# A Mamba block with an MoE stack: a front of eight single items, and ScalarE instructions of 1024 columns in the scan stage

**Trace summary.** The page is one execution under the profiler, slowest core; times in us unless marked ns, Lnnn a source line. Parts: engine busy times, 40 slices in busy tenths (PEclk is TensorE's granted clock), DMA queues, the critical chain, the costliest instruction groups (busy, mean ns, idle before and its releaser), DMA issues. The chain is left out here.

```text
span 2463.1 us, 52382 instructions
## 1 busy us (share of the span) xinstructions
PE 2165.1 (88%) x16672; PEld 1292.0 (52%) x16672; DVE 2088.7 (85%) x2997; ACT 1557.6 (63%) x2746; POOL 1206.6 (49%) x570
## 2 busy tenths in 40 slices
PE   4452899999999999999999993799899999999987
PEld 2221233333333333333333332788899989988886
DVE  7575799999999999999999993777877787777776
ACT  4553898888888888888888880334343434434332
POOL 3324356656566565665656652444444444454442
PEclk7675799999999999999999996899999999999998
DMA  4677221212212122122221214000100020000000
GB/s 119 188 215 215 54 45 39 42 41 44 45 38 42 42 43 45 37 42 43 42 45 37 42 34 142 1 1 0 35 1 0 0 69 1 0 1 1 9 9 17
DMA packets 355467, 114.88 MB, mean 47 GB/s; under 512 B 283001, under 2 KB 346113, under 8 KB 355137
## 3 DMA queue, kind: packets, MB, share of 16 engines
q1 hardware_dynamic: 350640, 110.79, 18.5%
q10 hardware_dynamic: 4752, 3.15, 0.4%
HBM read 67.98 MB, written 45.88 MB: 46 GB/s over the span
## 5 line engine op out<-in xcount | busy, mean ns | idle before, releaser
L1352 DVE TENSOR_TENSOR_SCAN arena<-behind 128x1040 f32<-128x1040 f32 x512 | 1185.8, 2354 | 36.2 <-ACT behind L876 30.7
L931 ACT ACTIVATE arena<-PS,arena 128x512 f32<-128x512 f32 x512 | 348.4, 689 | 544.7 <-PE PS L1118 543.8
L866 ACT ACTIVATE behind<-PS 128x512 f32<-128x512 f32 x1024 | 557.3, 597 | 135.2 <-DVE arena L1352 117.6
L876 ACT ACTIVATE behind<-PS 128x512 f32<-128x512 f32 x1024 | 585.7, 638 | 1.9 <-PE PS L1023 1.9
L1039 PE MATMUL PS<-arena 128*32 128x128 f32 x8192 | 565.6, 406 | 4.0 <-DVE arena L1352 3.9
L1130 PE MATMUL PS<-arena 128*128 128x128 f32 x4096 | 484.1, 278 | 23.7 <-DVE arena L1502 23.7
L1130 PEld LDWEIGHTS PS<-arena 128*128 128x128 f32 x4096 | 480.8, 195 | 34.8 <-DVE arena L1502 22.7
L1023 PE MATMUL PS<-arena 96*128 96x512 bf16 x1024 | 389.5, 392 | 53.5 <-ACT behind L876 3.6
L1118 PE MATMUL PS<-parts_xh,parts_w 128*128 128x512 f32 x1536 | 390.0, 407 | 25.3 <-DVE parts_w L1378 14.9
L1012 PE MATMUL PS<-arena,Ast 96*128 96x512 bf16 x1024 | 322.9, 389 | 35.6 <-DMA arena<-dl_d 33.0
L676 POOL COPY behind<-carry 128x64 f32<-128x64 f32 x128 | 262.9, 2055 | 184.5 <-DVE arena L1352 163.2
(11 more groups left out here) (116 smaller groups left out, 1437.9 us busy)
## 6 DMA issues: line engine op xcount, KB each, us to landing
dl_d<-arena SPq DMA_DIRECT2D x48, 256.0 KB, 3.3
du_d<-arena SPq DMA_DIRECT2D x48, 256.0 KB, 3.5
arena<-dl_d SPq DMA_DIRECT2D x512, 24.0 KB
arena<-b_d SPq DMA_DIRECT2D x64, 192.0 KB
arena<-du_d SPq DMA_DIRECT2D x512, 24.0 KB
b_d<-arena SPq DMA_DIRECT2D x48, 128.0 KB, 2.1
u_d<-arena SPq DMA_DIRECT2D x8, 512.0 KB, 5.1
sz_d<-arena SPq DMA_DIRECT2D x8, 512.0 KB, 5.6
```

The lines of the kernel that those rows point to most:

```text
L866: nc.scalar.activation(seg(dA[:, half])[:, j * GI:(j + 1) * GI, 1:], PS[:, j, :].rearrange("p (i t) -> p i t", t=TC), ACT.Exp).then_inc(ex ...
L876: nc.scalar.activation(seg(dB[:, G_])[:, :, 1 + OCT * oct_:1 + OCT * (oct_ + 1)], PS[:, 2 + oct_ % 2, :].rearrange("p (t d) -> p d t", d=G ...
L931: nc.scalar.activation(hT[:, e % 2, c], PS[:, HIDDEN[(GT * e + c) % 3], :], ACT.Gelu, bias=bias1[:, lp, e * GT + c:e * GT + c + 1]).then_i ...
L1352: nc.vector.tensor_tensor_scan(hb[kk][:, q * QD * SEG:(q + 1) * QD * SEG], dA[:, q % 2], dB[:, G_, lo:lo + QD * SEG], 0.0, ALU.mult, ALU.a ...
```

**Old kernel.**

| what | value |
|---|---|
| time, median of 3 | 2464.47 us |
| the profiled execution's own time | 2464.83 us |
| its span in the profile | 2463.1 us |
| VectorE (DVE) busy | 2088.7 us (85%) |
| TensorE (PE) matmul busy | 2165.1 us (88%) |
| ScalarE (ACT) busy | 1557.6 us (63%) |
| GpSimd (POOL) busy | 1206.6 us (49%) |
| first scan starts | 261.1 us |
| last scan starts | 1484.5 us |

**Reference program.**

```python
# x: (4, 1024, 128); d_inner 256, d_state 64, dt_rank 8, conv of 4 taps
xi, z = split(layernorm(x) @ W_in)
u = silu(causal_conv(xi) + conv_b)
dt_r, Bm, Cm = split(u @ W_xproj)               # 8, 64, 64
delta = softplus(dt_r @ W_dt + b_dt)
h_t = h_{t-1} * exp(delta_t * A) + (delta_t * u_t) * B_t
y_t = sum_n(h_t * C_t)
y = (y + u * D) * silu(z)
x = layernorm(2 * x + y @ W_out)
x = layernorm(x + moe(x))     # 4 layers, 4 experts, top 2, hidden 512
```

**Change tried.** The front becomes a loop over eight items, one tile each, where the engines' programs interleave steps of item k with steps of items k-1 and k+2. The loads of x run up to three items ahead of the stores. The tiles of the front are placed anew, so that the first tile of the scan stage is free, cleared and loaded from item 4 on. All clears are GpSimd's, and `a_end` goes. The last item's parts are finished beside the first scans. In the scan stage one exponential and one copy of 1024 columns each take the place of two of 512, and TensorE's matmuls wait and signal by pairs. The new helpers `load_x`, `store_parts`, `take_xnT`, `take_xi`, `first_part_delta`, `first_part_du`, `second_part`, `turn_x`, `inner`, `gate_of`, `turn_du`, `input_moments`, `input_norm`, `convolve`, `steps` and `remainder` hold the steps of before, each for one item.

```diff
+            def load_x(k):
+                it, bb = k // 2, k % 2
+                if k > 1:
+                    sp.wait_ge(a_xn, k - 1)
+                sp.dma_start(xt[bb], x[it // 2 * 2 + bb, it % 2 * TT:(it % 2 + 1) * TT, :]
+                             .rearrange("(s p) h -> p s h", p=P)).then_inc(a_x[bb], 16)
+
+            def store_parts(k):
+                it, bb = k // 2, k % 2
+                sp.wait_ge(a_p2, k + 1)
+                for p in range(PAIRS):
+                    src = part[bb][X_PART[p]]
+                    sp.dma_start(dl_d[it, bb, p].rearrange("(h p) t -> p h t", p=P),
+                                 src[:, 0].rearrange("p (h t) -> p h t", t=TT)).then_inc(a_rows[bb], 16)
+                    sp.dma_start(du_d[it, bb, p].rearrange("(k p) d -> p k d", p=P),
+                                 src[:, 1].rearrange("p (k d) -> p k d", d=DI)).then_inc(a_rows[bb], 16)
+
+            load_x(0)
+            load_x(1)
...
-            sp.wait_ge(a_end, 4)
-            sp.wait_ge(a_rows[0], ROW_STORES * BP)
-            sp.wait_ge(a_stored[0], A_STORES * BP)
-            sp.wait_ge(a_stored[1], A_STORES * BP + 16)
-            sp.wait_ge(a_ast, 32)
-            for kk in range(NBLK):
-                sp.wait_ge(cleared[kk], 2)
-                load_args(0, 0, kk)
-                load_products(0, 0, kk)
-                if kk == 0:
+            for k in range(ITEMS):
...
+            for k in range(ITEMS):
+                it, bb = k // 2, k % 2
+                if 1 <= k < ITEMS - 3:
+                    load_x(k + 3)
+                sp.wait_ge(a_sz, k + 1)
+                sp.wait_ge(a_u, k + 1)
+                for dram, s in ((u_d, u_s), (sz_d, sz_s)):
+                    sp.dma_start(dram[it, bb].rearrange("(h p) t -> p h t", p=P), s[bb]).then_inc(a_stored[bb], 16)
+                if k == 4:
+
+                    sp.wait_ge(clear_d[0], 1)
+                    for i in range(2):
+                        sp.wait_ge(a_rows[i], ROW_STORES)
+                    load_args(0, 0, 0)
+                if k == LAST:
+                    sp.wait_ge(clear_u[0], 1)
+                    load_products(0, 0, 0)
+                sp.wait_ge(a_bc, k + 1)
+                sp.dma_start(c_d[it, bb], bc_t[bb][0:N]).then_inc(c_stored[bb], 16)
+                if k == LAST:
+                    sp.wait_ge(clear_d[1], 1)
+                    load_args(0, 0, 1)
+                    sp.wait_ge(clear_u[1], 1)
+                    load_products(0, 0, 1)
+                    for i in range(2):
+                        sp.wait_ge(c_stored[i], 16)
                     load_c(0, 0)
-            sp.wait_ge(a_rows[1], ROW_STORES * BP + 16)
+                if k > 0:
+                    store_parts(k - 1)
+                sp.wait_ge(a_blo, k + 1)
+                for p in range(PAIRS):
+                    sp.dma_start(b_d[it, :, bb, p, :].rearrange("(k p) n -> p k n", p=P),
+                                 b_part[bb][W_PART[p]].rearrange("p k b n -> p k (b n)")).then_inc(a_rows[bb], 16)
+            store_parts(LAST)
+            for i in range(2):
+                sp.wait_ge(a_rows[i], ROW_STORES * NIT)
+                sp.wait_ge(a_stored[i], A_STORES * NIT)
+                sp.wait_ge(c_stored[i], 16 * NIT)
...
+            def last_part(k):
+
+                pool.wait_ge(a_p1, k + 1)
+                nc.gpsimd.tensor_tensor(part[k % 2][2], rest[k % 2], part[k % 2][1], ALU.subtract).then_inc(a_p2, 1)
+
+            for k in range(ITEMS):
+                bb = k % 2
+                if k < ITEMS - 2:
+                    rsqrt(rs_a[:, bb], a_var, a_rs, k + 3)
+                if k == 1:
+
+                    pool.wait_ge(a_ast, 16)
+                    nc.gpsimd.memset(words(rhs_d[0]), 0.0).then_inc(clear_d[0], 1)
+                if k == LAST:
+                    pool.wait_ge(a_zp, ITEMS)
+                    pool.wait_ge(a_stored[0], A_STORES * NIT)
+                    nc.gpsimd.memset(words(rhs_u[0]), 0.0).then_inc(clear_u[0], 1)
+
+                    pool.wait_ge(a_conv, ITEMS)
+                    pool.wait_ge(a_stored[1], A_STORES * NIT)
+                    nc.gpsimd.memset(words(rhs_d[1]), 0.0).then_inc(clear_d[1], 1)
+
+                    pool.wait_ge(a_u, ITEMS)
+                    pool.wait_ge(a_delta, LAST)
+                    nc.gpsimd.memset(words(rhs_u[1]), 0.0).then_inc(clear_u[1], 1)
+                if k > 0:
+                    last_part(k - 1)
+
+                pool.wait_ge(a_brest, k + 1)
+                nc.gpsimd.tensor_copy(b_part[bb][1][:, :, bb, :], b_rest[bb]).then_inc(a_bmid, 1)
+                pool.wait_ge(a_bmid, k + 1)
+                nc.gpsimd.tensor_tensor(b_part[bb][2][:, :, bb, :], b_rest[bb], b_part[bb][1][:, :, bb, :],
+                                        ALU.subtract).then_inc(a_blo, 1)
...
+                if not held(blk):
+                    pool.wait_ge(a_du, ITEMS)
+                    pool.wait_ge(a_blo, ITEMS)
                 slots(2 * blk + 1, c, pair, kk, 1)
+                if not held(blk):
+                    last_part(LAST)
+                    pool.wait_ge(a_rows[0], ROW_STORES * NIT)
+                    nc.gpsimd.memset(cd, 0.0).then_inc(prepared, 1)
+                    pool.wait_ge(prepared, 2)
...
+            for k in range(2):
+                take_xnT(k)
+                take_xi(k)
+            for k in range(ITEMS):
+                bb = k % 2
+                if k > 1:
+                    act.wait_ge(a_stored[bb], A_STORES * (k // 2))
+                act.wait_ge(a_zp, k + 1)
+                nc.scalar.activation(sz_s[bb], PS[:, 4 * bb + 2:4 * bb + 4, :], ACT.Silu).then_inc(a_sz, 1)
+                act.wait_ge(a_conv, k + 1)
+                if k > 1:
+                    act.wait_ge(a_du, k - 1)
+                for h in range(HALVES):
+                    last = nc.scalar.activation(u_s[bb][:, h], conv[bb][:, h], ACT.Silu, bias=chan_s[:, h, KC:KC + 1])
+                last.then_inc(a_u, 1)
+                if 0 < k < LAST:
+                    take_xi(k + 1)
+                if k > 0:
+                    first_part_delta(k - 1)
+                act.wait_ge(a_dtp, k + 1)
+                nc.scalar.activation(dtr_s[bb][N:N + R, :], PS[N:N + R, 4 * bb, :], ACT.Identity).then_inc(a_dtr, 1)
+                if k > 0:
+                    first_part_du(k - 1)
+
+                if k > 1:
+                    act.wait_ge(a_p2, k - 1)
+                act.wait_ge(a_v, k + 1)
+                for h in range(HALVES):
+                    last = nc.scalar.activation(mag[bb][:, h], PS[:, 4 * bb + 2 + h, :], ACT.Abs,
+                                                bias=chan_s[:, h, KC + 1:KC + 2])
+                last.then_inc(a_mag, 1)
+                act.wait_ge(a_mag, 2 * k + 1)
+                nc.scalar.activation(mag[bb], mag[bb], ACT.Exp, scale=-1.0).then_inc(a_mag, 1)
+                if k > 0:
+                    second_part(k - 1)
+                act.wait_ge(a_onep, k + 1)
+                nc.scalar.activation(lg[bb], one_p[bb], ACT.Ln).then_inc(a_ln, 1)
+                if k < ITEMS - 2:
+                    take_xnT(k + 2)
...
             def exponent(s, half):
 
                 if held(s - 1):
 
                     act.wait_ge(scan_done, s - 1)
-                for j in range(2):
-                    act.wait_ge(arg_ready, 2 * s + j + 1)
-                    nc.scalar.activation(seg(dA[:, half])[:, j * GI:(j + 1) * GI, 1:],
-                                         PS[:, j, :].rearrange("p (i t) -> p i t", t=TC), ACT.Exp
-                                         ).then_inc(exp_done, 1)
-
-            def take_products(group, G_, oct_):
-
-                if oct_ == 0 and held(group - 1):
+                act.wait_ge(arg_ready, s + 1)
+                nc.scalar.activation(seg(dA[:, half])[:, :, 1:],
+                                     PS[:, 0:2, :].rearrange("p j (i t) -> p (j i) t", t=TC), ACT.Exp
+                                     ).then_inc(exp_done, 1)
+
+            def take_products(group, G_, r):
+
+                if r == 0 and held(group - 1):
 
                     act.wait_ge(scan_done, QPG * (group - 1))
-                act.wait_ge(dbp, group * NOCT + oct_ + 1)
-                nc.scalar.activation(seg(dB[:, G_])[:, :, 1 + OCT * oct_:1 + OCT * (oct_ + 1)],
-                                     PS[:, 2 + oct_ % 2, :].rearrange("p (t d) -> p d t", d=GD), ACT.Identity
+                act.wait_ge(dbp, group * QPG + r + 1)
+                nc.scalar.activation(seg(dB[:, G_])[:, :, 1 + 2 * OCT * r:1 + 2 * OCT * (r + 1)],
+                                     PS[:, 2:4, :].rearrange("p o (t d) -> p d (o t)", d=GD), ACT.Identity
                                      ).then_inc(evac_done, 1)
...
+                    if q == 0 and not held(blk):
+                        second_part(LAST)
+                        act.wait_ge(a_blo, ITEMS)
                     if not (last and G_ == 1):
```

(178 more changed lines are left out.)

446 lines of the change are left out of this document (162 added, 284 removed).

**Estimate beforehand.** The prediction took waiting to bound the front and VectorE, busy 789 of 800 us, the scans, with the layers behind untouched. Sum: 2464.5 - 60 + 4 = 2408 us, range 2384 to 2434 in 8 of 10 cases.

**After the run.** The kernel now needs 1.8% less time.

The changed kernel takes 2420.47 us (median of 4 runs, 2418.47 to 2422.54) against 2464.36 us before: ratio 0.982, 95% interval 0.9807 to 0.9832, or 43.9 us less. The profiled execution has a span of 2417.7 us.

A forecast was written before the change was run, and what follows sets the result against it.

The forecast's parts named there:

- The front is bound by waiting, and items that overlap shorten it.: Front: waits, not an engine, set its time; overlapping items fill them, so the first scan starts 60 us earlier.
- An item takes 20 to 21 us, estimated from the engines' work and the chain of one item.: Front loop: 20 to 21 us an item, with VectorE's own work about 18 us and one chain kept in each item.
- Eight items from 16 us end at 180 us, and the first scan comes 20 us later.: End of front: eight items end about 180; last step size, GpSimd's clears and first products add some 20; first scan near 200.
- 4 us given back in the first blocks, for waits beside the last stores.: First scan blocks: the last stores run beside the first block, and waits there cost 4 us.
- Zero net from ScalarE's longer instructions in the scans.: Scan stage: fewer, longer ScalarE instructions bring at most about 10 us, but TensorE's pairs wait longer; zero net.
- The rival: Scan stage: each scan waits 0.12 us, 512 scans cost 61 us, kernel ends near 2470 us; chance of slower 0.04.

**Why the prediction came out as it did.**

The main cause of the 43.9 us: the first scan starts 50.3 us earlier, at 210.8 instead of 261.1 us, and the largest part of that is the end of the front. VectorE's last front step ahead of the scans ended at 222.5 us before and at 204.6 after, 17.9 us earlier; 2.3 of those are the last item's remainder (two subtractions that prepare its second bf16 part), which now runs among the scans. The gap from there to the first scan fell from 38.6 to 6.2 us, which is 32.4 of the 50.3. With only the loads of the first tiles put back behind the stores, the changed kernel took 2450.9 us, so about two thirds of the gain hang on them. But they can't be had alone. The overlap of items and the new placing of the tiles let clears and loads run beside the last item's work: in the kernel before, with its passes of two tiles, loading ahead of the last stores, together with shorter clears, gained only 4 us. The new front without the longer ScalarE instructions took 2423.4 us (ratio 0.9831, interval 0.9815 to 0.9848, against 0.982), so the gain is the front's.

- *The front is bound by waiting, and items that overlap shorten it.* Right. VectorE's share rose from 70% to 86% of the loop, though some 15 of those 127 us are instructions that stand still beside GpSimd.
- *An item takes 20 to 21 us, estimated from the engines' work and the chain of one item.* This step failed; it is the term that was mis-sized. The first two took 20.0 and 20.7 us, the next five 23.5 to 24.0, on average 22.8. The estimate left out that VectorE and GpSimd keep each other waiting: GpSimd's subtraction for the third bf16 part, 3.8 to 4.1 us long, fell on the filter's first multiplies, and VectorE lost 2.8 to 3.1 us in each of six items. Within the changed kernel that is as long as the step from 20.7 to 23.7 us. With the subtraction cut to 32 of its 2048 columns the filter's multiplies took 1.0 us in every item, the first scan came 10.3 us earlier and the kernel took 2405.7 us; with it moved behind the filter the wait fell on the step size, and the kernel took 2438.0 us. But taking the wait away did not bring 20.7 back: four items then took 23.1 to 23.2 us, because, as far as the traces show, TensorE's four matmuls of the step-size product ran at its lower clock, 3.77 us instead of 1.98. One item in which they took 1.98 was 19.0 us long, with 2.5 us less of VectorE's work. The estimate had no term for that either. No run changed the clock alone, so its share is read from traces and not shown.
- *Eight items from 16 us end at 180 us, and the first scan comes 20 us later.* The items ended near 199.5 us, 19.5 later than forecast. The end was forecast too long: the first products were loaded beside the last item, and 11.3 us sufficed. The two errors left the first scan 10.8 us later than the forecast 200.
- *4 us given back in the first blocks, for waits beside the last stores.* It was 6.4 in the first 30 scans, and 5.9 over the stage. The size is near by luck, but the cause was another: not the stores (0.55 us), but the last item's remainder of 2.3 us, a scan held for 2.1 us by GpSimd, and waits for ScalarE of 1.8 us.
- *Zero net from ScalarE's longer instructions in the scans.* Right. Alone, in the kernel before, they gave a ratio of 1.0007 (0.9998 to 1.0017). VectorE was the limit at 789 of 800 us. The freed 46 us of ScalarE turned into idle time, and the 6.6 us of scans waiting for a copy were replaced by 9.3 us in which VectorE's chunk norm waits for GpSimd.
- *The rival: each scan 0.12 us longer, because copy, products, arguments and exponential no longer overlap inside a pair.* It did not come. TensorE's pair of products starts only after the whole copy, but exponential and copy together take 2.08 us of a scan's 2.36, and scans waited for them for 0.6 of 800 us.

The sum said 56 us less and it was 43.9, a miss of 12.1. The first scan came 50.3 us earlier where the sum had 60, which is 9.7; the scan stage adds 1.9, and the layers behind gave 1.0 back. The remaining 1.5 us lie between the profiled executions (45.4 us apart) and the medians. In part two errors cancelled: an item of 22.8 instead of 20.5 us on average and the short end of the front.

**What to carry to other kernels.**

When two stages are joined, look first at what stands between the last step of one and the first step of the next; here clears, loads and a queue's order held 39 us, and 32 of them came back, against 18 by the overlap of the loop itself. When work of two engines is laid side by side, count VectorE's multiplies and two-input instructions on SBUF tiles beside GpSimd's two-input ones as one after the other, and look for a place beside VectorE's statistics or its work that reads PSUM, which ran at their usual pace here. When a wait is taken away, look at the same product again in the new trace: its pace can have changed. VectorE was busy for 99% of the scan stage, and shortening ScalarE's instructions there gained nothing.

**What the runs showed of the hardware.**

VectorE and GpSimd held each other up, in the rows shown here until about the end of the other's instruction. Beside GpSimd's subtraction of 2048 columns, a 4-column VectorE multiply took 2.38 us instead of 0.17 and two 512-column ones 3.81 instead of 1.0, each ending within 0.9 us behind GpSimd's subtraction; a two-input VectorE instruction took 4.97 instead of 1.23; GpSimd took 5.10 instead of 3.81 when VectorE was first. Four statistics instructions took 0.87 us beside it, as elsewhere, and a cast and a subtraction that read PSUM took 0.42 us each, as elsewhere. The Trainium skill, "SBUF — State Buffer", section "Who interferes with whom", says this of the read and write ports that the two share: whoever starts first holds them for the whole instruction, against VectorE's two-port copies and multiplies and, when GpSimd reads SBUF, against its two-input operations. The traces agree, with the numbers above.

TensorE's granted clock from 24 to 172 us was 0.73 of full speed in the changed kernel, with 206 GB/s moved by DMA and TensorE busy for 102.7 of 148 us. With the subtraction cut it was 0.68, with TensorE busy for 115.4. The same four products of the step size took 1.98 us in every item of the changed kernel and 3.77 in most items of the two kernels with the subtraction moved or cut, about the ratio of its two levels, 2.4 and 1.2 GHz. The four projections ahead of them took 3.69 us in seven of the changed kernel's eight items, after 4.7 to 11.1 us in which TensorE was idle, and 1.94 us in the first, after 2.9.
